# Nine looked-up fields become five for two of four tiles, products come in halves, and the gathers run in a ring of three

**Trace summary.** The page is one execution under the profiler, slowest core; times in us unless marked ns, Lnnn a source line. Parts: engine busy times, 40 slices in busy tenths (PEclk is TensorE's granted clock), DMA queues, the critical chain, the costliest instruction groups (busy, mean ns, idle before and its releaser), DMA issues.

```text
span 160.7 us, 3201 instructions
## 1 busy us (share of the span) xinstructions
PE 151.9 (94%) x1224; PEld 143.2 (89%) x1224; DVE 107.6 (67%) x307; ACT 79.5 (49%) x220; POOL 72.5 (45%) x76
## 2 busy tenths in 40 slices
PE   6989999669999999969999999999999999999994
PEld 6978799669999999968999999989999999999993
DVE  3436599999999785995376799956639996222000
ACT  1121439833996639544225781644328764552032
POOL 2777374775976463564573554456370000000000
PEclk9999999969999999985899999999999999999999
DMA  4999010000870103000000000000000000000000
GB/s 155 351 399 353 15 15 8 14 12 9 271 288 9 16 16 148 12 14 8 8 12 14 13 6 10 13 12 8 12 12 6 2 0 4 0 4 0 0 0 1
DMA packets 4929, 9.04 MB, mean 56 GB/s; under 512 B 1617, under 2 KB 3217, under 8 KB 4914
## 3 DMA queue, kind: packets, MB, share of 16 engines
q1 hardware_dynamic: 2130, 5.99, 10.4%
q0 software_dynamic: 2176, 1.12, 4.7%
q10 hardware_dynamic: 608, 1.74, 2.9%
HBM read 8.84 MB, written 0.00 MB: 55 GB/s over the span
## 4 chain that ended last, share of the span: by engine, by line
PE 74%; DVE 12%; DMA 5%; ACT 4%; issue 3%; ACTq 0%; DVEq 0%
PE bank L376 20%; PE bank L389 12%; PE bank L384 12%; PE bank L316 11%; DMA w2t<-in_w2t_dram 5%; PE bank L427 3%; DVE prod L852 3%; ACT diag L561 3%; PE bank L333 3%; DVE prod L855 3%; DVE w1p L684 2%; PE bank L397 2%; PE bank L417 2%; PE bank L415 2%; DVE prod L700 2%
## 5 line engine op out<-in xcount | busy, mean ns | idle before, releaser
L286 POOL DMA_INDIRECT rows<-in_tbl_dram,idx x68 | 71.6, 1053 | 47.6 <-DMA rows<-in_tbl_dram,idx 24.8
L376 PE MATMUL bank<-diag,prod 128*128 128x108 f32 x256 | 34.4, 291 | 4.3 <-ACT ct_a L514 2.6
L376 PEld LDWEIGHTS bank<-diag,prod 128*128 128x128 f32 x256 | 33.0, 205 | 5.8 <-issue 4.9
L534 ACT COPY t<-bank 128x432 f32<-128x432 f32 x32 | 15.0, 522 | 28.2 <-PE bank L376 16.4
L389 PEld LDWEIGHTS bank<-t,v 128*128 128x128 f32 x208 | 23.9, 192 | 0.5
L561 ACT ACTIVATE diag<-prod,quad 128x512 f32<-128x512 f32 (+2 forms) x44 | 20.9, 556 | 6.8 <-DVE prod L700 5.8
L389 PE MATMUL bank<-t,v 128*128 128x128 f32 x208 | 24.1, 275 | 0.0
L316 PE MATMUL bank<-small,idb 128*128 128x256 f32 (+1 forms) x72 | 22.3, 431 | 0.7 <-issue 0.4
L737 DVE COPY t<-bank 16x96 f32<-16x96 f32 (+1 forms) x48 | 11.4, 238 | 16.7 <-PE bank L384 16.1
L684 DVE TENSOR_TENSOR w1p<-bank,chosen 128x320 f32<-128x320 f32 (+2 forms) x28 | 15.1, 538 | 9.9 <-PE bank L316 4.1
L384 PE MATMUL bank<-diag,prod 128*80 128x44 f32 x256 | 21.4, 248 | 0.0
(11 more groups left out here) (75 smaller groups left out, 165.7 us busy)
## 6 DMA issues: line engine op xcount, KB each, us to landing
idb<-in_idt_dram SPq DMA_DIRECT2D x4, 576.0 KB, 5.3
small<-in_small_dram SPq DMA_DIRECT2D x2, 640.0 KB
rows<-in_tbl_dram,idx POOLq DMA_INDIRECT x68
w2t<-in_w2t_dram ACTq DMA_DIRECT2D x2, 512.0 KB
wt<-in_W_top_dram SPq DMA_DIRECT2D x2, 512.0 KB, 4.2
w1p<-in_w1p_dram ACTq DMA_DIRECT2D x1, 640.0 KB
w2t<-in_w2t_dram SPq DMA_DIRECT2D x1, 640.0 KB
w1t<-in_w1t_dram SPq DMA_DIRECT2D x1, 512.0 KB, 3.7
```

Source lines behind the costliest of these rows:

```text
L286: pool.indirect_dma_start(rows[t][:, f, :], None, tables[f], bass.IndirectOffsetOnAxis(ap=idx[:, t, f:f + 1], axis=0)).then_inc(s_got[t][p ...
L376: mm = nc.tensor.matmul(m0[:, g % GBANK, :, 0:JW], prod[:, G, 0:P], diag[:, G, :, :], start=True, stop=True)
L534: ins = nc.scalar.copy(t0[:, :, n:n + NBANK], src)
```

**Old kernel.**

| what | before |
|---|---|
| median of 3 runs | 162.08 us (161.51 to 162.55) |
| the profiled execution's own time | 162.47 us |
| its span in the profile | 160.7 us |
| TensorE busy | 151.9 us, 94% of the span |
| VectorE busy | 107.6 us, 67% |
| ScalarE busy | 79.5 us, 49% |
| GpSimd busy | 72.5 us, 45% |
| 68 gathers, line 286 | 71.6 us busy, 47.6 us idle before them, 24.8 us of it ended by a gather's landing |
| 72 lookup matmuls, line 316 | 22.3 us busy |

**Task.**

```python
e = jnp.stack([tbl_f[ids[:, f]] for f in range(26)], axis=1)      # 512 x 26 x 32
x1 = jnp.einsum('bik,bjk,hij->bhk', e, e, W1) + b1[None, :, None]
x2 = jnp.einsum('bik,bjk,hij->bhk', x1, e, W2) + b2[None, :, None]
z = jnp.sum(jnp.concatenate([x1, x2], axis=1), axis=-1)
h = jnp.concatenate([z, dense_ctx], axis=1)
h = jnp.maximum(h @ W_top1 + b_top1, 0.0)
h = jnp.maximum(h @ W_top2 + b_top2, 0.0)
y = h @ W_top3
```

**Change tried.** Four things are changed together. The number of picks of a tile becomes `PICKED`: seven for tiles 0 and 1, three (five fields) for tiles 2 and 3, whose other 21 fields are gathered; 68 gathers become 76, and the one-hot rows and the lookup steps follow. The gathers past the first 20 each wait for the gather three before them, in place of the full stops, and the first ones are paced differently. The low products come in two halves of 16 groups, the second half behind the first half of the last products, and TensorE waits for each half apart. Some orders change: ScalarE's spreading and factor copies at the start of tiles 0 and 1, VectorE's one-hot and turns behind the bands of a tile, and the bank of the last layer (6 becomes 5), with its wait.

```diff
-PACE = [0, 0, 0, 0, 0, 1, 1, 2, 3, 4, 5, 6, 7, 8, 10, 11, 13, 14, 16, 17, 18, 19]
-PAUSES = [(0, 9), (0, 12), (0, 15), (1, 21), (2, 25)]
+PACE = [0, 0, 0, 0, 0, 1, 1, 2, 3, 4, 5, 6, 7, 8, 9, 9, 10, 12, 13, 14]
+WINDOW = 3
...
-LOOKED = [(0,), (1, 2), (3, 4), (5, 6)]
+PICKED = [7, 7, 3, 3]
+GATHERS = [(t, part, f) for t in range(TILES) for part in range(3) for f in gathered(t, part)]
+def in_ring(k):
+    return sum(t > 0 and i % WINDOW == k % WINDOW for i, (t, _, _) in enumerate(GATHERS[:k]))
+LOOKED = {1: [(), (), (0, 1), (2,)], 2: [(), (0,), (1,), (2,)]}
...
+            for k, (t, part, f) in enumerate(GATHERS):
+                if k < len(PACE):
+                    if PACE[k]:
+                        pool.wait_ge(s_sf, PACE[k])
+                else:
+                    pool.wait_ge(s_got[k % WINDOW], 16 * in_ring(k))
+                pool.indirect_dma_start(
...
                 if s == 0:
-                    pe.wait_ge(s_pa, t + 1)
+                    pe.wait_ge(s_pa, 2 * t + 1)
                     if t == 0:
                         pe.wait_ge(s_late, 1)
-                        pe.wait_ge(s_sf, CROSSES - 3)
+                        pe.wait_ge(s_sf, CROSSES - 4)
                     pe.wait_ge(s_diag, (t + 1) * len(PARTS) - 1)
+                if s == STEPS // 2:
+                    pe.wait_ge(s_pa, 2 * t + 2)
...
+                if more and t == 0:
+                    take_factor(t + 1, 0)
                 if more:
                     spread(t + 1, 0)
+                if more and t:
                     take_factor(t + 1, 0)
...
+            def lows(t, half):
                 dve.wait_ge(s_fac[0], t + 1)
-                products_low(nc.vector, prod, factors[0]).then_inc(s_pa, 1)
+                n = GROUPS // 2
+                products_low(nc.vector, prod, factors[0], half * n, n).then_inc(s_pa, 1)
...
+            def products(t):
+                f0, f1, col = PARTS[2]
+                if t:
+                    lows(t, 0)
                 turn(t, 2)
...
+                lasts(t, 0)
+                lows(t, 1)
+                lasts(t, 1)
...
+            for t in range(1, TILES - 1):
+                take_bands(t, 0)
+                one_hot(t + 1)
+                for s in range(1, STEPS):
                     take_bands(t, s)
+                    for i in LOOKED[t][s]:
+                        pick(t + 1, i)
+                turn(t + 1, 0)
+                turn(t + 1, 1)
+                products(t + 1)
```

More of the change, by code:

```diff
@@ L68 @@
 ORDER = [2, 6, 7, 9, 16, 10, 14, 0, 1, 3, 4, 5, 8, 11, 12, 13, 18, 23, 15, 17, 19, 20, 21, 22, 24, 25]
-PARTS = [(0, A0, COL_B, 7), (A0, 23, COL_A, 18), (23, FIELDS, COL_A + 23 - A0, 23)]
-PACE = [0, 0, 0, 0, 0, 1, 1, 2, 3, 4, 5, 6, 7, 8, 10, 11, 13, 14, 16, 17, 18, 19]
-PAUSES = [(0, 9), (0, 12), (0, 15), (1, 21), (2, 25)]
+PARTS = [(0, A0, COL_B), (A0, 23, COL_A), (23, FIELDS, COL_A + 23 - A0)]
+PACE = [0, 0, 0, 0, 0, 1, 1, 2, 3, 4, 5, 6, 7, 8, 9, 9, 10, 12, 13, 14]
+WINDOW = 3
 SMALL = [0, 1, 2, 3, 4, 5, 6, 16, 17]
@@ L84, with looked, gathered @@
 CBITS = 7
-NEEDS = [5, 7, 7]
-LOOKED = [(0,), (1, 2), (3, 4), (5, 6)]
+PICKED = [7, 7, 3, 3]
+FIRST = [sum(PICKED[:t]) for t in range(TILES + 1)]
+NEEDS = [[sum(SMALL[e0] < PARTS[part][1] for e0, _ in PICKS[:n]) for part in range(3)] for n in PICKED]
+def looked(t):
+    return PICKS[PICKED[t] - 1][1]
+def gathered(t, part):
+    return [f for f in range(*PARTS[part][0:2]) if f not in SMALL[:looked(t)]]
+GATHERS = [(t, part, f) for t in range(TILES) for part in range(3) for f in gathered(t, part)]
+def in_ring(k):
+    return sum(t > 0 and i % WINDOW == k % WINDOW for i, (t, _, _) in enumerate(GATHERS[:k]))
+LOOKED = {1: [(), (), (0, 1), (2,)], 2: [(), (0,), (1,), (2,)]}
 WARM = 22
@@ L176, in dlrm_tower @@
         L1 = [bank[3], bank[4], bank[5], bank[0]]
-        L2, L3 = bank[1:3], bank[6]
+        L2, L3 = bank[1:3], bank[5]
         factors = [bank[6][:].rearrange("p (g f) -> p g f", f=A0),
@@ L193, in dlrm_tower @@
         s_idx = sem("s_idx")
-        s_got = [[sem(f"s_got{t}_{part}") for part in range(3)] for t in range(TILES)]
+        s_got0 = [sem(f"s_got0_{part}") for part in range(3)]
+        s_got = [sem(f"s_got{i}") for i in range(WINDOW)]
         s_w1p, s_w1t, s_vec, s_wt = (sem(n) for n in ("s_w1p", "s_w1t", "s_vec", "s_wt"))
@@ L254, in _ @@
             sp.dma_start(w2t[:, j0:j1, :], io["w2t"][:, j0:j1, :]).then_inc(got, 16)
-            sp.dma_start(idb[:, 1, :], on_all(io["idt"], 1)).then_inc(s_idb[1], 16)
+            sp.dma_start(idb[:, 1, 0:looked(1) * P], on_all(io["idt"], 1)).then_inc(s_idb[1], 16)
             sp.wait_ge(s_m0, 1)
@@ L263, in _ @@
             for t in range(2, TILES):
-                sp.wait_ge(s_em, (t - 1) * len(PICKS))
-                sp.dma_start(idb[:, t % 2, :], on_all(io["idt"], t)).then_inc(s_idb[t], 16)
+                sp.wait_ge(s_em, FIRST[t - 1])
+                sp.dma_start(idb[:, t % 2, 0:looked(t) * P], on_all(io["idt"], t)).then_inc(s_idb[t], 16)
             sp.wait_ge(s_y, TILES)
@@ L278, in _ @@
             pool.wait_ge(s_idx, 16)
[L279 to L292, removed]
+            for k, (t, part, f) in enumerate(GATHERS):
[5 more added lines that the diff above has]
+                pool.indirect_dma_start(
+                    rows[t][:, f, :], None, tables[f],
+                    bass.IndirectOffsetOnAxis(ap=idx[:, t, f:f + 1], axis=0)).then_inc(
+                        s_got[k % WINDOW] if t else s_got0[part], 16)
         @block.tensor
@@ L309, in look_up @@
                     pe.wait_ge(s_pb, t * PRODS)
-                if t > 1 and pick == 1:
-                    pe.wait_ge(s_y, t - 1)
                 if t or pick >= 2:
-                    pe.wait_ge(s_pick, t * len(PICKS) + pick - 1)
+                    pe.wait_ge(s_pick, FIRST[t] + pick - 1)
                 for e in range(e0, e1):
@@ L377, in step @@
                 mm.then_inc(s_m0, 1)
+                if t == 0 and s == 0:
+                    pe.wait_ge(s_sf, CROSSES - 3)
+                if t and s == 1:
+                    pe.wait_ge(s_y, t)
                 if s >= 2:
@@ L481, in _ @@
                     if more:
-                        for pick in LOOKED[s]:
+                        for pick in LOOKED[t][s]:
                             look_up(t + 1, pick)
@@ L556, in spread @@
             def spread(t, part):
-                f0, f1, col, _ = PARTS[part]
+                f0, f1, col = PARTS[part]
                 act.wait_ge(s_turn[part], t + 1)
@@ L565, in take_factor @@
             def take_factor(t, part):
-                f0, f1, col, _ = PARTS[part]
+                f0, f1, col = PARTS[part]
                 act.wait_ge(s_turn[part], t + 1)
-                act.wait_ge(s_pick, (t + 1) * len(PICKS))
+                act.wait_ge(s_pick, FIRST[t + 1] - (part == 0))
                 nc.scalar.copy(factors[part][:, :, 0:f1 - f0], prod[:, :, col:col + f1 - f0]).then_inc(s_fac[part], 1)
@@ L592, in _ @@
             spread(0, 0)
-            for q in range(FOLDS + 1, CROSSES - 3):
+            for q in range(FOLDS + 1, CROSSES - 6):
                 take(q)
             spread(0, 1)
-            for q in range(CROSSES - 3, CROSSES):
+            for q in range(CROSSES - 6, CROSSES):
                 take(q)
@@ L608, in _ @@
                     evict(t)
+                if more and t == 0:
+                    take_factor(t + 1, 0)
                 if more:
                     spread(t + 1, 0)
+                if more and t:
                     take_factor(t + 1, 0)
+                if more:
                     take_factor(t + 1, 1)
@@ L648, in one_hot @@
                 dve.wait_ge(s_idb[t], 16)
-                link(nc.vector.tensor_scalar(idb[:, t % 2, :], idb[:, t % 2, :], CROWS - 1, None, ALU.bitwise_and))
+                n = looked(t) * P
+                link(nc.vector.tensor_scalar(idb[:, t % 2, 0:n], idb[:, t % 2, 0:n], CROWS - 1, None, ALU.bitwise_and))
                 linked()
-                nc.vector.tensor_scalar(onehot[:, t % 2, :], idb[:, t % 2, :], placef_of[:, 0:1], None,
+                nc.vector.tensor_scalar(onehot[:, t % 2, 0:n], idb[:, t % 2, 0:n], placef_of[:, 0:1], None,
                                         ALU.is_equal).then_inc(s_oh, 1)
@@ L680, in pick @@
                     dve.wait_ge(s_ch, 1)
-                dve.wait_ge(s_em, t * len(PICKS) + i + 1)
+                dve.wait_ge(s_em, FIRST[t] + i + 1)
                 if t or i:
-                    dve.wait_ge(s_sum, t * len(PICKS) + i)
+                    dve.wait_ge(s_sum, FIRST[t] + i)
                 nc.vector.tensor_tensor(
@@ L687, in pick @@
                     with_dims(chosen[:, t, e0, 0:1], (MAXC, n), (0, EMB), (1, cs)), ALU.mult).then_inc(s_pick, 1)
-                dve.wait_ge(s_pick, t * len(PICKS) + i + 1)
+                dve.wait_ge(s_pick, FIRST[t] + i + 1)
                 nc.vector.tensor_reduce(rows[t][:, SMALL[e0]:SMALL[e0] + n, :],
@@ L693, in turn @@
```

(65 more changed lines are left out.)

**Estimate beforehand.** From tile 1's first pair step the chain was taken as almost only TensorE. Gains 4.6 + 1.8 + 3.0 = 9.4 us, of which 8.3 was taken, gave 153.8 us, between 150.5 and 158.5.

**After the run.** The kernel now needs 32.1% more time.

The kernel became slower: 216.11 us, median of 10 runs (212.35 to 229.59), beside 161.56 us for the kernel before (10 runs); the ratio is 1.321, with a 95% interval of 1.313 to 1.330. Some runs of a kernel are a few per cent longer than its others; ratios are taken without them, medians with them. The profiled execution took 217.34 us, its span is 215.6 us. TensorE is as busy as before (151.5 us); some 55 us of standing still are new.

The account below looks back on a forecast made before the run.

Parts of the forecast that it names:

- 4.6 us for dropped lookups: Tiles 2 and 3: the last four lookups, two pieces of 1.15 us, leave TensorE's chain; 2.30 us for each tile.
- 1.8 us for a wait of TensorE at tile 1's start: TensorE's 1.77 us idle for VectorE's products, a transpose and ScalarE's copies should close with half the products ahead.
- 3.0 us for its clock there: Step with lookup at tile 1's start took 7.7 us, at tile 2 4.7; most of 3.0 us should return, not surely.
- the eight added gathers: On GpSimd: 0.95 us each, no cost if they flow; three under way should hide the landing (full stop 2.24 us).
- The strongest way to be slower: Three under way pace gathers at about 1.9 us; tile 3's last land near 134 us; 165 us; slower given 0.05.

**Why the prediction was wrong.**

The forecast was 153.8 us, from 4.6 us for dropped lookups, 1.8 us for a wait of TensorE at tile 1's start and 3.0 us for its clock there, with the eight added gathers free "if they flow". The measured median is 216.11 us.

The step that failed is the last one: that gathers cost nothing if they flow, three under way in place of full stops. They flowed better than forecast, 1.25 us apart without one wait, and that was the harm. The main cause of the slowdown is that the ring of three, in which a gather waits only for the one three before it, took away the full stops. Put alone into the kernel before, it took that kernel from 162.71 to 206.72 us; full stops after every fourth gather, put into the changed kernel, brought it from 216 to 178.44 us. While gathers follow one another without a break, TensorE's finished work reaches the other engines late: transposes started by 63.4 us reached ScalarE at 89 to 118 us, and VectorE, waiting for a lookup, stood still for up to 39.7 us. In two other kernels whose gathers ran so, matmuls that wait for nobody also started 0.7 to 4.2 us apart, where 0.1 us is usual. The first matmuls on tile 1's products began at 132.5 us in place of 69.9, 62.6 us later; from there to the end the changed kernel was 7.7 us faster, about what was forecast of the lookups and the clock.

A break in the stream cures it, not GpSimd's rest: with a 2.7 us memset on GpSimd before every fourth gather the long standstill was gone (182.42 us), and with each gather waiting for the one two before it, in pauses of 0.3 to 1.3 us that by estimate always left a gather under way, it stayed (210.81 us). The Trainium skill, "TensorE: Matmul & The Clock Gate", section "The cost: per-tile semaphore tail", fits about 26 ns to each count that the matmuls of tiles packed into the array raise at their end. The matmuls here are not packed so, and their counts came over 25 us late beside the gathers, which no term of that fit allows for. The Trainium skill, "SBUF — State Buffer", section "Who interferes with whom", knows one contention between engines, the port pair of VectorE and GpSimd; VectorE stood idle for up to 39.7 us at a time in the standstill, so that pair does not explain it. Two plain causes are out as well: the granted clock was still 1.00 when the last transposes came 1.4 us apart (59 to 64 us), and the DMA engines were busy a tenth of the time. What inside the chip holds TensorE the runs do not show.

The forecast read the full stops (2.24 us each in the profile) as pure cost and did not ask what else ended with them. The trace before had a sign of it: a copy on ScalarE that waits for matmuls over near 37.1 us ran at 38.90 us, in the first pause after eight gathers in a row.

The strongest way to be slower was seen in part. It had the gathers paced at 1.9 us by the ring, the last landing near 134 us, and 165 us for it. The ring did not pace them, but the stops that cure the standstill do: with stops the changed kernel's gathers came 1.76 us apart, the last started at 140.6 us, and VectorE waited 30 us for landings. Twenty-one gathers took 36.9 us where TensorE needs 27.5 us a tile. That is the second cause, the 16 us by which the kernel with stops is still slower than the one before; it is read from that kernel's waits, and fewer gathers with the same stops were not tried. Moving four fields from lookups to gathers overdraws GpSimd as soon as its stops are paid: 17 gathers at 1.71 us (29.1 us) had just filled a tile of 29.8 us.

The terms of the sum: the lookups gave 2.29 us from tile 2 to tile 3, where 2.30 had been read for each tile. The stretch from tile 1 to tile 2 gave 3.15 us more than its lookups, where 3.0 had been forecast of the clock, but some runs of the kernel before have a mean granted clock of 1.00 (159.5 us), so that this gain is not surely the change's own. The 1.8 us of wait did not come: with the products halved alone, tile 1's steps began at the same 69.90 us, and the kernel took 1.008 times as long as before (161.70 us), no gain. TensorE's wait was gone, but VectorE and TensorE came to it later by as much: halving put 2.9 us of products behind a landing at tile 0 for which VectorE then stood idle, and everything it did for tile 1 moved back. The forecast looked at the last link only.

**What to carry to other kernels.**

A pause that looks like pure cost may be what lets other engines through: before taking one out, look at what runs in it, above all at waits that the profile puts down to "remote" or to no instruction. In this kernel indirect gathers beside TensorE work wanted a break of some 2 us every few gathers, and their budget is counted with the breaks (here 1.7 to 1.8 us a gather, not 1.25). An offload from a busy engine to an idle one has to fit the idle one's real pace in each tile, whatever its busy share says (45% here).

**What the runs showed of the hardware.**

Beside back-to-back indirect gathers on GpSimd, 128 rows of 128 bytes each at 1.25 to 1.37 us, TensorE was held back in all three kernels that ran them so (206.72 to 216.11 us): counts that its matmuls raise arrived up to tens of microseconds late, and in two of the three, matmuls that wait for nobody started 0.7 to 4.2 us apart. The traces give starts of matmuls, not the moment a count is raised, so whether the matmuls ended late or only their counts came late stays open. VectorE's count was not late: at 74.47 us TensorE began 0.05 us after the VectorE multiply that it waited for (74.00 us, 0.42 us long). Breaks of 2.1 to 3.3 us after every fourth gather, by a full stop or by a memset, removed the standstill (178.44 and 182.42 us).
